# A gated cross-attention block on one core: KA in two slots, one transfer for o, half of the spread of P issued by ScalarE, and a new order for the last tiles

## The edit

KA gets two slots. o comes back from HBM in one transfer, with Wo's rows laid out to match on the host. The residual ring has 8 slots instead of 7. SyncE's step is reordered. From tile 4 to tile LAST - 4, and for the last tile, SyncE issues only two of the four transfers of P and ScalarE the other two, just before it rounds o. Block scales and cq get two slots, and the last three tiles use two PSUM banks in turn for the quantisation (b_Y, and b_K once the projections of K are done). The steady loops end two tiles earlier on some engines, and the order of the last tiles is written anew on all engines.

```diff
-    RING = 7
+    RING = 8
-        QA, KA = sb("QA", [P, D]), sb("KA", [P, D])
+        QA, KA = sb("QA", [P, D]), sb("KA", [P, 2, D])
-        blk = sb("blk", [P, 8, NB])
-        cq = sb("cq", [P, D])
+        blk = sb("blk", [P, 2, 8, NB])
+        cq = sb("cq", [P, 2, D])
+        def bank_Y(t):
+            return b_K if t in (LAST - 2, LAST) else b_Y
+        def halved(t):
+            return 4 <= t < LAST - 3 or t == LAST
+        def apart(t):
+            return t >= LAST - 2
 # SyncE
-                for c in range(NQ if t < LAST else NQ // 2):
+                for c in range(NQ // 2 if halved(t) else NQ):
                     q = slice(QD * c, QD * c + QD)
                     sp.dma_start(PBD[q, c, :], PT[q, :]).then_inc(pbd_in, 16)
-                for m in range(NQ):
-                    sp.dma_start(oT[QD * m:QD * m + QD, :].rearrange("p (j e) -> p j e", j=NQ),
-                                 o_dram.rearrange("(j d) (m e) -> m d j e", j=NQ, m=NQ)[m]).then_inc(o_in, 16)
+                sp.dma_start(oT[:, :].rearrange("p (j e) -> p j e", j=NQ),
+                             o_dram.rearrange("(j d) (m e) -> (d m) j e", j=NQ, m=NQ)).then_inc(o_in, 16)
             for i in range(2, LAST - 3):
+                send_o(i - 1)
                 send_v(i)
-                load_r(i + 2)
                 load_c(i + 3)
-                if i >= 4:
-                    store(i - 4)
                 fetch_o(i - 1)
                 fetch_v(i)
                 spread_K(i + 1)
                 spread_P(i)
                 load_x(i + 4)
-                send_o(i)
+                load_r(i + 3)
+                if i >= 4:
+                    store(i - 4)
...
 # ScalarE
-            def spread_last_P():
-                act.wait_ge(PT_ok, NT)
-                act.wait_ge(PV_mm, LAST)
+            def spread_P_rest(t):
+                act.wait_ge(PT_ok, t + 1)
+                act.wait_ge(PV_mm, t)
                 for c in range(NQ // 2, NQ):
                     q = slice(QD * c, QD * c + QD)
                     act.dma_start(PBD[q, c, :], PT[q, :]).then_inc(pbd_in, 16)
-            for i in range(4, LAST - 2):
+            for i in range(4, LAST - 3):
                 newton2(i - 2)
                 exponential(i)
                 normalise2(i - 2)
                 newton1(i + 1)
                 mask(i + 1)
                 normalise1(i + 1)
+                spread_P_rest(i)
                 high_o(i - 1)
                 dequantised_T(i - 3)
...
 # VectorE
-                if valid(t - 1):
-                    dve.wait_ge(kbd_in, 64 * t)
-                dve.transpose(by_token(KA[:, :]), heads(b_K[:, :])).then_inc(KA_ok, 1)
+                if valid(t - 2):
+                    dve.wait_ge(kbd_in, 64 * (t - 1))
+                dve.transpose(by_token(KA[:, t % 2, :]), heads(b_K[:, :])).then_inc(KA_ok, 1)
-            for i in range(4, LAST - 1):
+            for i in range(4, LAST - 3):
...
 # TensorE, the end (the warm matmuls fill idle time)
-            for i in range(4, LAST - 1):
+            for i in range(4, LAST - 3):
...
+            attend(LAST - 2)
+            feed_forward(LAST - 6)
+            scores(LAST - 1)
+            project_Q(LAST)
+            project_o(LAST - 3)
+            transpose_xdq(LAST - 5)
+            pe.wait_ge(Q_raw, NT)
+            warm(5, b_Q)
+            project_o(LAST - 2)
+            attend(LAST - 1)
+            scores(LAST)
+            feed_forward(LAST - 5)
+            warm(3, b_Q)
+            transpose_xdq(LAST - 4)
+            warm(2, b_Q)
+            feed_forward(LAST - 4)
+            warm(12, b_Q)
+            project_o(LAST - 1)
+            attend(LAST)
+            warm(3, b_Q)
+            transpose_last_o()
+            warm(5, b_Q)
+            project_o(LAST)
+            transpose_xdq(LAST - 3)
+            warm(2, b_Q)
+            feed_forward(LAST - 3)
+            warm(11, b_Q)
...
```

More of the change, by code:

```diff
@@ L300, in _ @@
                 load_x(i + 4)
-                send_o(i)
+                load_r(i + 3)
+                if i >= 4:
+                    store(i - 4)
+            send_o(LAST - 4)
             send_v(LAST - 3)
-            load_r(LAST - 1)
             load_c(LAST)
-            store(LAST - 7)
             fetch_o(LAST - 4)
@@ L308, in _ @@
             spread_K(LAST - 2)
-            spread_P(LAST - 3)
-            send_o(LAST - 3)
             send_v(LAST - 2)
             load_r(LAST)
-            store(LAST - 6)
-            fetch_o(LAST - 3)
+            spread_P(LAST - 3)
             fetch_v(LAST - 2)
+            store(LAST - 7)
+            send_o(LAST - 3)
+            send_v(LAST - 1)
             spread_K(LAST - 1)
             spread_P(LAST - 2)
+            fetch_o(LAST - 3)
             send_o(LAST - 2)
-            send_v(LAST - 1)
-            store(LAST - 5)
[L321 to L329, removed]
+            fetch_o(LAST - 2)
+            spread_K(LAST)
+            fetch_v(LAST - 1)
+            spread_P(LAST - 1)
+            send_v(LAST)
+            fetch_v(LAST)
+            send_o(LAST - 1)
+            store(LAST - 6)
+            fetch_o(LAST - 1)
+            spread_P(LAST)
+            store(LAST - 5)
             store(LAST - 4)
@@ L388, in b @@
                 def b(k):
[L389 removed]
+                    return blk[:, t % 2, k, :]
                 pool.wait_ge(bmax_ok, t + 1)
@@ L464, in _ @@
             low_x(4)
-            for i in range(2, LAST - 2):
+            for i in range(2, LAST - 3):
                 normalise_P(i)
@@ L474, in _ @@
                 residual2(i - 2)
-            normalise_P(LAST - 2)
+            normalise_P(LAST - 3)
+            bias_K(LAST - 1)
+            low_ctx(LAST)
+            bias_Q(LAST - 2)
+            low_o(LAST - 4)
+            residual(LAST - 4)
+            block_scales(LAST - 5)
+            normalise_P(LAST - 2)
+            bias_Q(LAST - 1)
+            residual2(LAST - 5)
+            residual(LAST - 3)
+            residual(LAST - 2)
+            bias_K(LAST)
+            low_x(LAST)
+            low_o(LAST - 3)
             block_scales(LAST - 4)
[L477 to L480, removed]
+            normalise_P(LAST - 1)
+            low_o(LAST - 2)
             residual2(LAST - 4)
-            normalise_P(LAST - 1)
+            bias_Q(LAST)
+            residual(LAST - 1)
             block_scales(LAST - 3)
[L484 to L488, removed]
             normalise_P(LAST)
             low_o(LAST - 1)
+            residual(LAST)
+            block_scales(LAST - 2)
+            residual2(LAST - 3)
             residual2(LAST - 2)
-            residual(LAST - 1)
-            residual(LAST)
+            residual2(LAST - 1)
             block_scales(LAST - 1)
-            residual2(LAST - 1)
             residual2(LAST)
@@ L596, in normalise2 @@
                 act.wait_ge(ln2_r, 8 * t + 8)
-                if valid(t - 1):
+                if t == 0:
+                    act.wait_ge(wlow_ok, 2)
+                elif apart(t):
+                    act.wait_ge(xdq_ok, t - 1)
+                    act.wait_ge(KA_ok, NT)
+                else:
                     act.wait_ge(xdq_ok, t)
-                else:
-                    act.wait_ge(wlow_ok, 2)
-                act.activation(b_Y[:, :], R[:, t % RING, :], ACT.Identity, bias=w[:, s, 11:12],
+                act.activation(bank_Y(t)[:, :], R[:, t % RING, :], ACT.Identity, bias=w[:, s, 11:12],
                                scale=w[:, s, 12:13]).then_inc(xh2_ok, 1)
@@ L606, in steps_of_y @@
                 if valid(t - 1):
-                    act.wait_ge(r_ok, t)
-                act.activation(cq[:, :], b_Y[:, :], ACT.Abs, scale=A4).then_inc(cq_ok, 1)
+                    act.wait_ge(r_ok, t - 1 if apart(t) else t)
+                act.activation(cq[:, t % 2, :], bank_Y(t)[:, :], ACT.Abs, scale=A4).then_inc(cq_ok, 1)
             def clamp_low(t):
                 act.wait_ge(r_ok, t + 1)
-                act.activation(b_Y[:, :], b_Y[:, :], ACT.Relu, bias=F4_MAX).then_inc(low_ok, 1)
+                act.activation(bank_Y(t)[:, :], bank_Y(t)[:, :], ACT.Relu, bias=F4_MAX).then_inc(low_ok, 1)
             def clamp_high(t):
                 act.wait_ge(low_ok, t + 1)
-                act.activation(b_Y[:, :], b_Y[:, :], ACT.Relu, bias=2 * F4_MAX, scale=-1.0).then_inc(cl_ok, 1)
-            def spread_last_P():
-                act.wait_ge(PT_ok, NT)
-                act.wait_ge(PV_mm, LAST)
+                act.activation(bank_Y(t)[:, :], bank_Y(t)[:, :], ACT.Relu, bias=2 * F4_MAX, scale=-1.0).then_inc(cl_ok, 1)
+            def spread_P_rest(t):
+                act.wait_ge(PT_ok, t + 1)
+                act.wait_ge(PV_mm, t)
                 for c in range(NQ // 2, NQ):
@@ L751, in _ @@
                 clamp_high(i - 2)
-            newton2(LAST - 4)
-            exponential(LAST - 2)
-            normalise2(LAST - 4)
[L755 to L759, removed]
+            high_ctx(LAST)
+            exponential(LAST - 3)
```

(181 more changed lines are left out.)

43 lines of the change are left out of this document (16 added, 27 removed).

## The computation

```python
Q = (layernorm(x) @ Wq.T + bq).reshape(32, 128, 16, 32)
K = (ctx @ Wk.T + bk).reshape(32, 128, 16, 32)
V = (ctx @ Wv.T + bv).reshape(32, 128, 16, 32)
score  = einsum('bshd,bsgd->bshg', Q, K)
attn   = einsum('bshg,bsgd->bshd', softmax(score), V).reshape(32, 128, 512)
x = x + tanh(g_xattn) * (attn @ Wo.T + bo)
# feed-forward: rows and weight quantised to FP4 values in blocks of 16, with FP8 block scales
xq, xs = quantize_nvfp4(layernorm(x));  wq, ws = quantize_nvfp4(weight)
x = x + tanh(g_ffn) * ((xq * xs) @ (wq * ws).T * output_scale + bias)
```

## Where the time went without the edit

| what | before |
|---|---|
| median of 3 runs | 541.43 us |
| the profiled execution: its own time, its span | 542.01 us, 540.2 us |
| granted TensorE clock, mean over the span | 0.981 of full |
| busy: TensorE, VectorE, GpSimd, ScalarE | 93%, 78%, 72%, 63% |
| chain that ended last, shares | TensorE 47%, SyncE's queue 27%, DMA 9%, ScalarE 5% |
| SyncE's queue issuing, steady stage (60 to 478 us): waiting for ScalarE's copy of o | 71.3 us in 27 waits |
| TensorE, same stage: waiting for the spread of P; for the low part of o | 6.9 us; 3.2 us |
| TensorE busy in 420 to 478, 478 to 500, 500 to 541 us | 56.75, 17.83, 27.29 us |

### One profiled run, no edit

The page is one execution under the profiler, slowest core; times in us unless marked ns, Lnnn a source line. Parts: engine busy times, 40 slices in busy tenths (PEclk is TensorE's granted clock), DMA queues, the critical chain, the costliest instruction groups (busy, mean ns, idle before and its releaser), DMA issues.

```text
span 540.2 us, 11602 instructions
## 1 busy us (share of the span) xinstructions
PE 500.9 (93%) x3931; PEld 368.1 (68%) x3962; DVE 423.5 (78%) x755; ACT 342.7 (63%) x859; POOL 387.3 (72%) x431
## 2 busy tenths in 40 slices
PE   6899999999999999999999999999999999988784
PEld 2676776776767676777777677777777777665441
DVE  1799988887878877788787888888888888876563
ACT  3567876666667665666767566666666676754342
POOL 7887787787767776887777677788777776854530
PEclk9999999999999999999999999999999999997797
DMA  7776566665666665667676666666676676543211
GB/s 271 250 211 190 163 166 174 180 160 160 168 172 189 178 179 159 148 162 185 176 191 186 176 182 177 174 167 173 169 188 184 186 188 177 151 128 94 68 39 40
DMA packets 126347, 90.19 MB, mean 167 GB/s; under 512 B 76112, under 2 KB 91984, under 8 KB 126288
## 3 DMA queue, kind: packets, MB, share of 16 engines
q1 hardware_dynamic: 125760, 89.32, 60.3%
q10 hardware_dynamic: 528, 0.13, 0.1%
HBM read 47.73 MB, written 24.90 MB: 134 GB/s over the span
## 4 chain that ended last, share of the span: by engine, by line
PE 47%; SPq 27%; DMA 9%; issue 5%; ACT 5%; DVE 4%; POOL 2%; ACTq 0%; DVEq 0%; POOLq 0%
PE bank L1247 12%; PE bank L1249 11%; PE bank L1248 11%; SPq L213 10%; DMA PBD<-PT 6%; PE bank L1323 6%; SPq L226 6%; SPq L203 5%; PE bank L1356 3%; PE bank L1310 3%; ACT oS L572 2%; DMA wraw<-in_L_xattn_Wq 2%; SPq L172 1%; SPq L231 1%; PE bank L1257 1%
## 5 line engine op out<-in xcount | busy, mean ns | idle before, releaser
L372 POOL TENSOR_TENSOR probs<-probs,srec 128x512 f32<-128x512 f32 x32 | 33.6, 1050 | 78.7 <-DVE srec L879 78.7
L612 ACT ACTIVATE bank<-bank 128x512 f32<-128x512 f32 x32 | 18.6, 582 | 82.0 <-DVE bank L957 82.0
L854 DVE STREAM_TRANSPOSE KA<-bank 128x512 f32<-128x512 f32 x32 | 34.5, 1079 | 39.0 <-DMA KBD<-KA 36.9
L1247 PE MATMUL bank<-WTh_o,oTh 128*128 128x512 f32 x128 | 52.8, 413 | 6.5 <-POOL oTl L406 6.0
L1247 PE MATMUL bank<-WTh_q,xTh 128*128 128x512 f32 x128 | 53.9, 421 | 0.2 <-DVE WTl_q L813 0.2
L1247 PE MATMUL bank<-WTh_v,cTh 128*128 128x512 f32 x128 | 53.0, 414 | 0.1
L1247 PE MATMUL bank<-WTh_k,cTh 128*128 128x512 f32 x128 | 51.0, 399 | 1.2 <-DVE KA L854 1.2
L1248 PE MATMUL bank<-WTl_o,oTh 128*128 128x512 f32 x128 | 51.8, 405 | 0.0
L1249 PE MATMUL bank<-WTh_o,oTl 128*128 128x512 f32 x128 | 51.8, 405 | 0.0
L1248 PE MATMUL bank<-WTl_q,xTh 128*128 128x512 f32 x128 | 50.7, 396 | 0.0
L1248 PE MATMUL bank<-WTl_k,cTh 128*128 128x512 f32 x128 | 50.6, 396 | 0.0
(11 more groups left out here) (140 smaller groups left out, 1359.5 us busy)
## 6 DMA issues: line engine op xcount, KB each, us to landing
cin<-in_ctx SPq DMA_DIRECT2D x32, 256.0 KB, 3.5
xin<-in_x_T SPq DMA_DIRECT2D x32, 256.0 KB, 2.9
R<-in_x SPq DMA_DIRECT2D x32, 256.0 KB, 3.0
KBD<-KA SPq DMA_DIRECT2D x128, 64.0 KB, 2.3
v_scratch<-vN SPq DMA_DIRECT2D x32, 256.0 KB, 2.5
VV<-v_scratch SPq DMA_DIRECT2D x32, 256.0 KB, 4.1
out<-R SPq DMA_DIRECT2D x32, 256.0 KB, 3.7
PBD<-PT SPq DMA_DIRECT2D x126, 64.0 KB, 2.0
```

Source lines behind the costliest of these rows:

```text
L854: dve.transpose(by_token(KA[:, :]), heads(b_K[:, :])).then_inc(KA_ok, 1)
L1247: pe.matmul(bank[:, :], h_, WTh[i][:, k, :], start=(k == 0), stop=False)
```

## A guess before measuring

The prediction took SyncE's loop to bound the middle of the run, with TensorE's own 14.62 us nearly as long; 541.4 less 3 (steady) less 5 (end) made 533.4 us, predicted as 533.5 us, range 524 to 543.

## Timing with the edit

Run time went down by 3.5%.

The changed kernel takes 521.64 us (median of 10 runs, 520.97 to 523.08) against 540.92 us for the kernel before, measured beside it (539.05 to 544.52): ratio 0.9645, 95% interval 0.9624 to 0.9665. The profiled execution took 521.71 us, its span is 519.9 us (before: 542.01 and 540.2).

What follows compares the result with a forecast made beforehand.

Steps and rivals of the forecast that it cites:

- the steady stage: Middle tiles: shortening SyncE's stretch before P gives a steady gain of about 3 us.
- the end: Last tiles: attention first, with two banks and two block slots for quantisation, overlaps the chains; 5 us, VectorE's order the limit.
- The mechanism of the steady stage: TensorE's loop 14.62 us, SyncE's 15.08 us mid-run; taking some 3.5 us from SyncE's stretch lands P well before TensorE wants it.
- the deduction for ScalarE: Before the rounding of o: ScalarE's two issues, 1.43 us, nearly use up 1 us of margin, leaving about 3 us gain.
- The way to slower that the forecast named: ScalarE delays o's projection 0.45 us beyond margin on 24 tiles (+6 us), end gains 2 us: 545 us; slower 0.15.
- The gain a tile: Steady stage: 15.08 or 14.85 less 14.62 us, so 0.2 to 0.4 us on 24 tiles.
- KA's second slot: Transpose of K runs without waiting for the spread; VectorE had slack, so it pays little.

## Review

### Why the time fell by more than twice what was forecast

The forecast added 3 us for the steady stage and 5 us for the end; the kernel won 19.3 us. The main cause is that SyncE's step no longer limits the steady stage. This was shown by putting SyncE's whole step back in the changed kernel, with ScalarE's half of P: it then took 534.96 us, 13.3 us more, and TensorE's waits for P returned (9.0 us in 13 waits). In the two profiled executions the stretch from tile 4 to tile 26 is 9.2 us shorter after the change. The second cause is the end of the kernel: 10.6 us shorter in the same two profiles, and worth 6.7 us in timed runs, since the kernel with the old step and the new end (534.96 us) took that much less than the kernel before beside it (541.65 us; 5.0 to 7.9 us by the interval).

- **The mechanism of the steady stage was right.** The forecast saw two loops of nearly the same length, TensorE's own at 14.62 us a tile and one through SyncE's queue, and said that taking about 3.5 us of issues out of the second leaves the first. After the change attention repeats every 14.62 us, and SyncE's queue holds 1% of the chain instead of 27%.
- **The step that failed in the steady stage is the deduction for ScalarE.** The forecast's own 0.2 to 0.4 us on 24 tiles makes 5 to 10 us, and 9.2 us were measured. It cut this to 3 us because two issues of 1.43 us by ScalarE, in front of the rounding of o, would nearly use up the 1 us by which the low part of o was ready ahead of its projection. The margin did shrink, to 0.38 us in the tile of the timeline after, but it held: the issues took 1.17 us, of which 0.71 us held ScalarE, and TensorE's waits for the low part of o from 101 to 430 us went from 1.6 us to 0.2 us. A margin that is not used up costs nothing, so there was nothing to deduct. The way to slower that the forecast named, 15.1 us a tile, rested on the same step.
- **The gain a tile was also read from the wrong stretch.** The forecast took a mean of 14.85 us from 240 to 478 us, which holds. But from 301 us on (tile 17) the kernel before already ran at 14.62 us with few exceptions, while from 116 us (tile 5) to there its periods were between 15.1 and 16.2 us. Over tiles 4 to 26 the mean was 331.3 / 22 = 15.06 us, so the gain is 15.06 - 14.64 = 0.42 us a tile, the upper end of the forecast's range. Why the period fell at tile 17 no run shows.

Two periods of attention in the kernel before, of 15.53 us and of 14.62 us, from the timeline of TensorE:

```profile
285.53 1.08 PE L1323 MATMUL bank<-PBD,VV 128*32 128x128 f32 x32 [0.52 <-DMA PBD<-PT]
...
301.06 1.08 PE L1323 MATMUL bank<-PBD,VV 128*32 128x128 f32 x32 [0.84 <-DMA PBD<-PT]
...
315.68 1.08 PE L1323 MATMUL bank<-PBD,VV 128*32 128x128 f32 x32
```

- **KA's second slot pays little, as forecast.** With SyncE's step put back and both slots kept, the stretch from tile 4 to tile 26 took 333.1 us, no less than the 331.3 us before. With the transpose of K waiting as with one slot, the changed kernel took 522.81 us, the same within the interval.
- **No one piece carries the steady gain; they stand in for one another.** In the changed kernel, letting SyncE issue all of P cost nothing (521.30 us) and fetching o in four transfers cost nothing that can be measured (523.06 us); the old order cost 2 to 4 us (525.49 us). Old order and four transfers together cost 5.8 us, all three 13.3 us. ScalarE's half of P is worth nothing in the full change and 7.5 us when the other two are undone. In the old kernel it alone won 6.5 us, only 3.1 of them in the steady stage, since o's return, which also goes through SyncE, was the next limit. Once TensorE's period is the limit, a shorter stretch mostly makes SyncE wait longer for ScalarE's copy of o: 96.1 us from 101 to 430 us in the changed kernel, 59.4 us when SyncE issues all of P.
- **The end was worth more than 5 us, and the step that failed there is that the forecast left out TensorE's clock.** It looked at the overlap of chains and at VectorE's order. The trace before shows 3.85, 2.75 and 4.91 us of idle TensorE, and the work behind each ran at a lower clock: the projections of o behind the first two started 5.0 and 5.4 us before the attention that follows them, where a projection at full clock takes 2.8 us. Filling these three idle times in the old kernel with warm matmuls kept the clock at full and made the kernel 3.6 us faster in the timed runs (interval 2.2 to 4.7). In the profile the end became 6.7 us shorter (107.5 to 100.8 us), but the profiled execution of the kernel before had a mean granted clock of 0.981, below those of all 21 executions of it beside the experiments (0.984 to 0.994), so its end is probably longer than usual. The clock is thus some half of what the end won by the timed runs (3.6 of 6.7 us) and some two thirds by the profiles (6.7 of 10.6 us).

The idle times of TensorE at the end behind which the clock fell, from its timeline before:

```profile
487.80 1.49 PE L1356 MATMUL bank<-WfT,xdT 128*128 128x512 bf16 x3 [3.85 <-ACT xdT L629]
...
503.97 0.77 PE L1247 MATMUL bank<-WTh_o,oTh 128*128 128x512 f32 x1 [2.75 <-POOL oTl L406]
...
529.80 1.89 PE L1356 MATMUL bank<-WfT,xdT 128*128 128x512 bf16 x4 [4.91 <-ACT xdT L629]
```

After the change the longest such wait from 464 us on is 1.4 us (columns: engine, line, waited for, us in total, times, longest):

```profile
PE bank L1436 <- ACT xdT L649: 2.4, 6, 0.6
PE bank L1403 <- DMA PBD<-PT: 1.8, 2, 1.4
PE bank L1321 <- DVE R L972: 1.7, 2, 1.1
PE bank L1327 <- POOL oTl L414: 1.4, 2, 0.9
```

and the granted clock is full until past the last projection, which ends near 500 us (columns: stretch, length, busy of TensorE, weight load, VectorE, ScalarE, GpSimd, granted clock, DMA share, GB/s):

```profile
478.00:493.00 15.00, 11.74 (x130) 6.90 (x133) 10.96 (x21) 9.10 (x26) 10.79 (x17) 1.00 0.44 124
493.00:520.00 27.00, 18.91 (x109) 8.80 (x100) 18.59 (x35) 13.70 (x33) 4.82 (x8) 0.97 0.11 40
```

What remains of the end, 6.7 - 3.6 = 3.1 us by the timed runs and 100.8 - 96.9 = 3.9 us by the profiles, is left for the new order and the second bank and block slots. They were not tried apart. By the program's order, in which a tile is normalised before the tile ahead of it has left the bank, one bank would leave the engines waiting for each other; no run shows this.

### What to carry to other kernels

Where two loops have nearly the same length, list the period of every tile before taking a mean: the gain is the sum of what each tile stands above the shorter loop, and a stretch that happens to run at the limit hides it. Cut the longer loop only until the shorter one rules; pieces beyond that are worth little, so undoing one of them in the final kernel says little about its worth in another, and the pieces have to be undone together too. A margin that shrinks without being used up is not a cost. At the end of a kernel, read the granted clock beside the idle times before blaming the chain, and compare it over several runs before taking a size from one profile.

### What the hardware showed beyond the forecast

The granted clock was 1.00 up to 478 us, 0.58 from 488 to 494 us, back at 0.96 from 494 to 504 us with warm matmuls in it, and 0.50 from 504 to 510 us: TensorE fell from its upper level of 2.4 GHz to the lower one of 1.2 GHz behind its idle times. The starts of matmuls in a projection of o stood 0.43 us apart at the lower level and 0.23 us at the upper one. The Trainium skill, "TensorE: Matmul & The Clock Gate", section "What's actually happening", says "the default state is throttled, and activity releases the throttle"; the trace agrees, since with warm matmuls in the idle times as the only edit the clock stayed at 1.00 from 479 to 508 us.

ScalarE's transfers of P landed 2.1 us after their issue and SyncE's 2.0 us (medians of 101 to 315 us), so a second issuing engine made the transfers themselves no faster. The Trainium skill, "DMA: Bandwidth & Descriptors", section "Issuing engines are not separate DMA queues", says that starting DMAs from several engines only saves the time that it takes to initiate them; these landing times agree, and with all of P issued by SyncE the changed kernel took 521.30 us, against 521.64 us with ScalarE's half.
